# Attention and mixture-of-experts block: the weighted sum of routed rows by matmuls in PSUM, the first four units' maxima over eight banks, and softplus steps on GpSimd

**Profile.** One profiled execution on the slowest core, in us unless ns is written; L12 is line 12 of the kernel. 1 busy time (PEld: TensorE's weight loads), 2 busy tenths in 40 slices (PEclk: granted clock), 3 DMA queues, 4 the chain that ended last, 5 costly groups with the idle time before them and its releaser, 6 DMA issues.

```text
span 182.3 us, 4501 instructions
## 1 busy us (share of the span) xinstructions
PE 161.1 (88%) x1617; PEld 115.6 (63%) x1617; DVE 132.8 (73%) x361; ACT 90.4 (50%) x184; POOL 85.9 (47%) x142
## 2 busy tenths in 40 slices
PE   7989999799999989899998999848999999779900
PEld 2458888555566756566765667626888888468800
DVE  1886977788786697987689976344878887534694
ACT  5696202141277785857654355532667676541000
POOL 6333755495068422488888730000066767670000
PEclk9999999999999999999999999996999999999985
DMA  4992357969003865408228426023255322233933
GB/s 109 367 371 68 116 103 147 127 168 171 2 2 68 186 218 178 146 5 249 77 77 202 146 90 204 32 61 112 63 150 189 114 97 88 88 115 106 372 129 115
DMA packets 20112, 24.73 MB, mean 136 GB/s; under 512 B 3115, under 2 KB 17435, under 8 KB 19963
## 3 DMA queue, kind: packets, MB, share of 16 engines
q1 hardware_dynamic: 17243, 19.17, 38.1%
q0 software_dynamic: 1872, 5.11, 8.0%
q10 hardware_dynamic: 976, 0.17, 0.5%
HBM read 13.04 MB, written 12.12 MB: 138 GB/s over the span
## 4 chain that ended last, share of the span: by engine, by line
PE 72%; DVE 18%; issue 4%; DMA 2%; ACT 2%; POOL 1%
PE ps L1205 10%; PE ps L1151 8%; PE ps L1333 8%; PE ps L1379 6%; PE ps L1284 6%; PE ps L1219 5%; PE ps L1352 4%; PE ps L1161 4%; PE ps L1192 4%; DVE xin L1086 3%; PE ps L1311 3%; PE ps L1368 3%; PE ps L1291 2%; PE ps L1237 2%; DVE top L804 2%
## 5 line engine op out<-in xcount | busy, mean ns | idle before, releaser
L507 POOL DMA_INDIRECT yt<-p_t,token_row x23 | 22.0, 958 | 35.5 <-ACT p_t L710 31.6
L619 ACT ACTIVATE p_t<-ps 128x768 f32<-128x768 f32 x32 | 25.8, 806 | 22.6 <-PE ps L1219 22.6
L1205 PE MATMUL ps<-qk 32*128 32x128 f32 (+1 forms) x256 | 29.6, 348 | 0.0
L1219 PE MATMUL ps<-qk 32*128 32x256 f32 (+1 forms) x256 | 29.5, 347 | 0.0
L1219 PEld LDWEIGHTS ps<-qk 32*128 32x128 f32 x256 | 21.8, 184 | 2.7 <-issue 1.7
L464 POOL TENSOR_SCALAR_AFFINE_SELECT p_t<-p_t 128x512 f32<-128x512 f32 x24 | 15.2, 650 | 17.2 <-ACT p_t L619 17.0
L803 DVE TENSOR_REDUCE top<-ps 128x2 f32<-128x256 f32 x32 | 13.5, 422 | 12.3 <-PE ps L1205 11.8
L804 DVE TENSOR_REDUCE top<-ps 128x2 f32<-128x512 f32 x32 | 21.8, 680 | 0.0
L1205 PEld LDWEIGHTS ps<-qk 32*128 32x128 f32 x256 | 16.7, 185 | 6.8 <-issue 6.8
L501 POOL DMA_INDIRECT xs<-xn,dest x16 | 15.7, 984 | 4.2 <-issue 4.2
L1333 PE MATMUL ps<-w,parts_s 128*128 x92 | 16.4, 322 | 1.4 <-DVE parts_s L1041 1.4
(11 more groups left out here) (179 smaller groups left out, 311.2 us busy)
## 6 DMA issues: line engine op xcount, KB each, us to landing
work<-xs SPq DMA_DIRECT2D x11, 256.0 KB, 2.7
xs<-zero SPq DMA_DIRECT2D x3, 768.0 KB, 4.4
scratch<-work SPq DMA_DIRECT2D x8, 256.0 KB, 4.8
qk<-scratch SPq DMA_DIRECT2D x16, 128.0 KB, 4.3
p_t<-yt SPq DMA_DIRECT2D x4, 512.0 KB, 5.4
w<-in_w SPq DMA_DIRECT2D x1, 1584.0 KB, 9.2
out<-xin SPq DMA_DIRECT2D x4, 256.0 KB, 2.1
flat<-in_w SPq DMA_DIRECT2D x1, 832.0 KB
```

Source lines behind the costliest of these rows:

```text
L507: pool.indirect_dma_start(yt[:, :], bass.IndirectOffsetOnAxis(ap=token_row[:, 2 * n + i:2 * n + i + 1], axis=0), y_s[:, n % YS, i, :], Non ...
L619: act.activation(p_t[:, u % RING, i:i + 2, 0:SPARE], ps[:, 4 + i:6 + i, 0:SPARE], ACT.Exp, scale=HD ** -0.5).then_inc(exp_done, 1)
L1205: mm = pe.matmul(ps[:, i, s * P:s * P + (s + 1) * P], qk[r, b, 0, g, s * P:(s + 1) * P], qk[r, b, 1, g, 0:(s + 1) * P], start=False, stop= ...
L1219: mm = pe.matmul(ps[:, 4 + i, s * SEQ:s * SEQ + (2 - s) * P], qk[r, b, 1, g, s * P:(s + 1) * P], qk[r, b, 0, g, s * P:], start=(s == 0 and ...
```

**Starting point.**

| what | before |
|---|---|
| time, median of 3 (range) | 184.04 us (183.75 to 184.13) |
| the profiled execution: its time, its span | 184.03 us, 182.3 us |
| mean granted TensorE clock, of full speed | 0.974 |
| busy: PE, DVE, ACT, POOL | 161.1, 132.8, 90.4, 85.9 us |
| chain that ended last: PE, DVE | 72%, 18% of the span |
| maxima reduces before the loop (L803, L804), mean of one | 424 ns, 679 ns |
| residual adds of `b_o` on POOL (L527) | 8 of 723 ns, from 38.16 us |
| first `select` on POOL (L464) starts | 49.89 us |
| shared add from PSUM (L1076), mean of one | 689 ns |
| weighted adds at the end (L1086) | 16 of 482 ns |

**Task.**

```python
xn = layernorm(x)                                   # 4 x 256 tokens, 256 wide
# attention: 16 heads of 16, q and k rotated, causal
q, k, v = rope(xn @ Wq + bq), rope(xn @ Wk + bk), xn @ Wv + bv
a = softmax(mask(q @ k.T / 4)) @ v @ Wo + bo
# experts: 8 of 176, two of them per token, and a shared one
s = sqrt(softplus(xn @ gate_w.T))
idx = top_k(s + gate_b, 2)                          # cw = s at the two picked, else 0
y = sum_e cw[:, e] * (silu(xn @ w1[e].T) * (xn @ w3[e].T)) @ w2[e].T
z = (silu(xn @ sw1.T) * (xn @ sw3.T)) @ sw2.T
out = x + a + y + z
```

**Change tried.**

- The weighted sum of the routed rows is made by TensorE. GpSimd multiplies the identity by each of the 16 columns of weights (128x128 diagonals, fp32, in the place of the first sequence's queries and keys). After the last `down`, TensorE multiplies each diagonal by its 128x256 rows from `back` and adds the product to the shared result, which now stays in PSUM bank f for the f-th pair of tiles. VectorE is left with one add of bank and residual per pair.
- The maxima of the first four units run on all four strips in turn, unit after unit in the two halves of PSUM.
- Seven softplus steps move from VectorE to GpSimd, ahead of its constants and residual adds. The reciprocal stays on VectorE, behind the second unit's maxima.

```diff
...
         hp = work[0:HR, words:words + 8 * P].bitcast(FP16).rearrange("p (r m k n t) -> p r m k n t", r=2, m=2, k=2, n=2)
+        weights_on = qk[:, 0, :, :, :].rearrange("p m g t -> p (m g t)").rearrange("p (c q) -> p c q", q=P)
         y_s = p_t[:, 2, :, :].rearrange("p i t -> p (i t)")[:, 0:YS * 2 * DIM].rearrange("p (r n d) -> p r n d", r=YS, n=2)
...
                     engine.wait_ge(ys_read, routed_to(w - 2))
-                else:
-                    engine.wait_ge(y_done, shared_to(w - 2))
...
+            pool.wait_ge(e_done, 1)
+            pool.tensor_scalar(gt[:, 2], gt[:, 1], 1.0, 0.0, ALU.add, ALU.add).then_inc(u_done, 1)
+            pool.wait_ge(u_done, 1)
+            step(pool.tensor_scalar(gt[:, 4], gt[:, 2], -1.0, 0.0, ALU.add, ALU.add))
+            step(pool.tensor_tensor(gt[:, 5], gt[:, 1], gt[:, 4], ALU.subtract))
+            pool.wait_ge(recip_done, 1)
+            step(pool.tensor_tensor(gt[:, 5], gt[:, 5], gt[:, 6], ALU.mult))
+            pool.wait_ge(ln_done, 1)
+            step(pool.tensor_tensor(gt[:, 5], gt[:, 5], gt[:, 3], ALU.add))
+            step(pool.tensor_scalar(gt[:, 7], z[:, :, :], 0.0, 0.0, ALU.max, ALU.add))
+            pool.tensor_tensor(gt[:, 7], gt[:, 7], gt[:, 5], ALU.add).then_inc(plus_done, 1)
             pool.affine_select(out=tri[:, :], in_=ones[:, :], compare_op=ALU.is_ge, fill=0.0, base=-1,
...
             assert sent >= 2 * TILES
+            pool.wait_ge(cw_done, 1)
+            pool.wait_ge(s1_ready, 2 * UNITS_A)
+            pool.wait_ge(s2_ready, 2 * UNITS_A)
+            for c in range(2 * TILES):
+                pool.tensor_scalar(weights_on[:, c, :], id_f[:, :], cw[:, c:c + 1], None, ALU.mult).then_inc(weights_set, 1)
             pool.wait_ge(inverse_done, 1)
...
-            def top_turned(u):
+            def top_turned(u, bank=6):
                     act.wait_ge(tops_in[u % TOPS], 16 * 2 * (u // TOPS))
-                act.activation(top_c[:, u % TOPS, :], ps[0:2 * GH, 6, SPARE:], ACT.Copy).then_inc(topt_done, 1)
+                act.activation(top_c[:, u % TOPS, :], ps[0:2 * GH, bank, SPARE:], ACT.Copy).then_inc(topt_done, 1)
...
             act.activation(spare[:, :], gt[:, 0, 0, 0:1], ACT.Exp, scale=-1.0)
-            top_turned(0)
-            top_turned(1)
+            top_turned(0, GH)
+            top_turned(1, 0)
...
                 h = slice(2 * half, 2 * half + 2)
-                dve.tensor_reduce(top[:, u, 0, h], ps[:, 2 * half:2 * half + 2, 0:P], AX.X, ALU.max)
-                dve.tensor_reduce(top[:, u, 1, h], ps[:, 2 * half:2 * half + 2, P:SPARE], AX.X, ALU.max).then_inc(max_done, 1)
+                lo = 2 * half + (GH * (1 - u % 2) if u < AHEAD else 0)
+                dve.tensor_reduce(top[:, u, 0, h], ps[:, lo:lo + 2, 0:P], AX.X, ALU.max)
+                dve.tensor_reduce(top[:, u, 1, h], ps[:, lo:lo + 2, P:SPARE], AX.X, ALU.max).then_inc(max_done, 1)
...
             dve.scalar_tensor_tensor(gt[:, 0], z[:, :, :], -1.0, z[:, :, :], ALU.mult, ALU.max).then_inc(abs_done, 1)
-            for half in range(2):
-                row_max(0, half)
-            dve.wait_ge(e_done, 1)
-            dve.tensor_scalar(gt[:, 2], gt[:, 1], 1.0, None, ALU.add).then_inc(u_done, 1)
-            row_max(1, 0)
-            dve.wait_ge(u_done, 1)
-            step(dve.tensor_scalar(gt[:, 4], gt[:, 2], -1.0, None, ALU.add))
-            row_max(1, 1)
-            step(dve.tensor_tensor(gt[:, 5], gt[:, 1], gt[:, 4], ALU.subtract))
-            row_max(2, 0)
-            step(dve.reciprocal(gt[:, 6], gt[:, 2]))
-            row_max(2, 1)
-            step(dve.tensor_tensor(gt[:, 5], gt[:, 5], gt[:, 6], ALU.mult))
-            row_max(3, 0)
-            dve.wait_ge(ln_done, 1)
-            step(dve.tensor_tensor(gt[:, 5], gt[:, 5], gt[:, 3], ALU.add))
-            row_max(3, 1)
-            step(dve.scalar_tensor_tensor(gt[:, 7], z[:, :, :], 0.0, gt[:, 5], ALU.max, ALU.add))
+            for u in range(AHEAD):
+                for half in range(2):
+                    row_max(u, half)
+                if u == 1:
+                    dve.wait_ge(u_done, 1)
+                    dve.reciprocal(gt[:, 6], gt[:, 2]).then_inc(recip_done, 1)
...
                     step(dve.tensor_tensor(weighed[:, n * TILES:(n + 1) * TILES, :], gt[:, 14 + n], gt[:, 13], ALU.mult))
-                step(dve.tensor_reduce(cw[:, :], weighed[:, :, :], AX.X, ALU.add))
+                dve.tensor_reduce(cw[:, :], weighed[:, :, :], AX.X, ALU.add).then_inc(cw_done, 1)
...
                 if u == 0:
+                    dve.wait_ge(plus_done, 1)
                     step(dve.tensor_scalar(gt[:, 8], gt[:, 7], 1e-30, None, ALU.max))
...
-            def add_up(w):
-                f = ORDER[w][1]
-                dve.wait_ge(down_ready, w + 1)
-                dve.tensor_tensor(xin[:, 2 * f:2 * f + 2, :], ps[:, 6 + w % 2, :].rearrange("p (n d) -> p n d", n=2),
-                                  xin[:, 2 * f:2 * f + 2, :], ALU.add).then_inc(y_done, 1)
-            def combine(f):
-                dve.wait_ge(y_done, f + 1)
-                dve.wait_ge(back_in[f], 16)
-                for t in (2 * f, 2 * f + 1):
-                    for n in range(2):
-                        c = n * TILES + t
-                        ins = dve.scalar_tensor_tensor(xin[:, t, :], back[:, 2 * t + n, :], cw[:, c:c + 1], xin[:, t, :],
-                                                       ALU.mult, ALU.add)
-                        if n == 0:
-                            step(ins)
-                ins.then_inc(combined, 1)
+            def add_up(f):
+                dve.wait_ge(summed, f + 1)
+                dve.tensor_tensor(xin[:, 2 * f:2 * f + 2, :], ps[:, f, :].rearrange("p (n d) -> p n d", n=2),
+                                  xin[:, 2 * f:2 * f + 2, :], ALU.add).then_inc(combined, 1)
...
                     attended_last(3)
-                if w >= 1 and ORDER[w - 1][0] == SHARED:
-                    add_up(w - 1)
             h_low(UNITS - 1)
-            add_up(UNITS - 2)
-            for f in range(TILES // 2 - 1):
-                combine(f)
-            add_up(UNITS - 1)
-            combine(TILES // 2 - 1)
+            for f in range(TILES // 2):
+                add_up(f)
...
-            def masks(half):
-                for i in (2 * half, 2 * half + 1):
+            def masks(half, first=0):
+                for i in (first + 2 * half, first + 2 * half + 1):
                     pe.matmul(ps[:, i, :].rearrange("p (c t) -> p c t", t=P)[:, 0:3:2, :], id_b[:, :],
...
             pe.wait_ge(stack_in[0], 16 * GH)
+            def unit_maxes(u):
+                b, g = divmod(u, GROUPS)
+                first = GH * (1 - u % 2)
+                for half in range(2):
+                    masks(half, first)
+                for s in range(2):
+                    for i in range(GH):
+                        r = slice(STRIP * i, STRIP * (i + 1))
+                        mm = pe.matmul(ps[:, first + i, s * P:s * P + (s + 1) * P], qk[r, b, 0, g, s * P:(s + 1) * P],
+                                       qk[r, b, 1, g, 0:(s + 1) * P], start=False, stop=True, skip_group_check=True)
+                mm.then_inc(s1_ready, 2)
+            def warm_free(u, times):
+                for _ in range(times):
+                    pe.matmul(ps[:, GH * (1 - u % 2), :], ones[:, :], ones[:, :].unsqueeze(1).to_broadcast([P, GH, P]),
+                              start=True, stop=True)
             for u in range(AHEAD):
-                for half in range(2):
-                    warm(1)
-                    max_free(u, half)
-                    masks(half)
-                    maxes(u, half, 0)
-                    maxes(u, half, 1)
-                if 2 <= u < 4:
-                    top_turn(u - 2)
+                if u >= 2:
+                    pe.wait_ge(topt_done, u - 1)
+                warm_free(u, 2)
+                unit_maxes(u)
+                if 1 <= u < 3:
+                    pe.wait_ge(max_done, 2 * u)
+                    pe.matmul(ps[0:2 * GH, GH * (u % 2), SPARE:], top[:, u - 1, :, :].rearrange("p s i -> p (s i)"), id_f[:, :],
+                              start=True, stop=True, skip_group_check=True).then_inc(topt_ready, 1)
...
                 (kind, n), bank = ORDER[w], 6 + w % 2
-                y_free(pe, w)
+                if kind == ROUTED:
+                    y_free(pe, w)
                 if kind == SHARED:
+                    bank = n
+                    pe.wait_ge(s2_done, PAIRS)
                     pe.wait_ge(at_done, (2, 4, 5, 5)[n])
...
                             mm = pe.matmul(ps[:, bank, i * DIM:(i + 1) * DIM], hp[:, w % 2, m, k, i, :], weight,
-                                           start=(kind == ROUTED and m == 0 and i == 0 and k == 0), stop=(m == 1 and k == 1),
+                                           start=(kind == ROUTED and m == 0 and i == 0 and k == 0), stop=(kind == ROUTED and m == 1 and k == 1),
```

(15 more changed lines are left out.)

**Outcome.** New time over old: 1.0159, so slower.

| what | before | after |
|---|---|---|
| time, median (range) | 183.89 us (182.93 to 184.13) | 185.99 us (185.54 to 187.16) |
| ratio, 95% interval | | 1.0159 (1.0113 to 1.0205) |
| profiled execution: time, span | 184.03, 182.3 us | 187.16, 185.0 us |
| busy PE, DVE, POOL | 161.1, 132.8, 85.9 us | 166.3, 124.0, 97.8 us |

The kernel became slower by 1.1 to 2.1%; the medians lie 2.1 us apart. The profiled execution was the slowest of the four. Its span grew by 2.7 us, and the timelines say where. First the end, in the timeline of the changed kernel (start us, us, engine, line); these rows answer to the earlier trace rows.

The account below looks back on a forecast made before the run. The prediction took TensorE's sum to bound the end and VectorE the maxima ahead of the loop. From 184.04 us, plus 1.4 for the end and minus 0.9 for the earlier loop, it forecast 184.6 us, range 183.5 to 185.5.

Parts of the forecast that it names:

- The end becomes 1.4 us longer: After the last product: 16 fp32 matmuls in 6.9 us, a hand-over and one add, 7.75 us against 6.3 before.
- VectorE becomes the bound of the maxima ahead of the loop: Maxima of the first four units: VectorE at 1.02 us a half replaces TensorE as the bound, 2.04 us a unit.
- 0.5 us of bubbles: In the maxima ahead of the loop: the third and fourth unit wait for a turned maximum and ScalarE's copy.
- The loop therefore starts 0.9 us earlier: Start of the attention loop: near 46.2 us, 0.9 us earlier, a gain the coupled loop should carry to the end.
- GpSimd's adds end near 50 us: GpSimd's residual adds: held until the reciprocal at about 42 us, they end near 50, where its first select stood.
- slack hides this: Early attention loop: GpSimd's later residual adds were expected to cost no time.
- the first term: After the last product: the sum on TensorE and one add make the end 1.4 us longer.

**Why the forecast had the direction and missed the size.**

The main cause of the measured loss is the end. TensorE's weighted sum and the last add take 1.44 us more than VectorE's sixteen weighted adds did, in the span after the last product (11.27 against 9.83 us); with the new end alone the kernel is 1.2% slower (0.8 to 1.6%). The gain that should have paid for part of it, an earlier start of the attention loop, did not come: with the new maxima and softplus alone the time is 1.0009 (0.9964 to 1.0054) of before.

- *The end becomes 1.4 us longer: 16 fp32 matmuls at 0.43 us, then one add.* Right: 6.92 us on the chain of waits against 6.9 forecast. VectorE's busy time fell by 8.8 us (132.8 to 124.0) and the end still grew, since nothing of the sum was put before the last product.
- *VectorE becomes the bound of the maxima ahead of the loop: 2.04 us a unit and 0.5 us of bubbles, done near 46.0.* The bound was right, the terms were not. A half unit took 0.93 us and not 1.02, which gives 7.4 us for 8.2. But VectorE waited 0.46 and 0.63 us for TensorE, and between the units came the reciprocal with 0.54 us, which the sum lacked. The maxima ended at 46.65, 0.7 us later than the sum has it and 1.3 us before the old kernel's 47.99.
- *The loop therefore starts 0.9 us earlier, near 46.2, and carries that to the end.* This step failed: in place of a gain of 0.9 us the front gave, by execution, a loss of 1.26 or a gain of 0.3. Two things were missing from it.
  - A loop that starts with unit 0 also needs unit 0's maxima back beside the queries. Before, TensorE worked until 47.1 and the transfer was there in time. After, TensorE waited 2.50 us for it, because on SyncE's queue it stood behind four strip loads and two stores. With these transfers on ScalarE's queue the loop started at 45.84 in place of 47.13. The Trainium skill's page DMA: Bandwidth & Descriptors (Queues, rings and completion order) has each of the two issuing engines, SyncE and ScalarE, own a row of rings on the same 16 DMA engines, consumed in ring order, with the engines alternating between rows packet by packet. By that rule, a small transfer in another row goes past the waiting loads, and the trace agrees: between 42 and 44 us 14 packets of ScalarE's queue moved among 203 of SyncE's, while on SyncE's queue the same transfer started to move at 45.36.
  - After the pause the granted clock was 0.54 from 47 to 50 us, which made the first unit 1.5 us longer (4.26 against 2.79 us with ten warming matmuls in the pause). Together these turned 0.9 us of gain into 1.26 of loss in the profiled execution. In another execution of the same kernel, in which the transfer landed by 46.67, the clock stayed up and the front gained 0.3 us. The forecast had counted bubbles in the maxima and had not asked what the last and longest one does to the clock.
- *GpSimd's adds end near 50 us, and slack hides this.* The end was right (50.3 us), the slack was not once the loop came early: no wait for GpSimd shows on TensorE, but VectorE beside it was slowed. With the first transfers on ScalarE's queue, three gate steps of VectorE took 1.90 us in place of 0.89, one beside the adds and one beside `select`s that the adds had held back. They were short again once the adds were elsewhere; there the adds stretched eight comparisons from 1.65 to 4.48 us. The old profile had shown it: steps on 64 elements took 0.46, 0.43 and 0.36 us beside the adds (38.16 to 43.65 us), and a step like the last of these took 0.21 behind them. The Trainium skill, SBUF — State Buffer (Who interferes with whom), says that GpSimd shares a port pair with VectorE, which VectorE takes in `tensor_scalar` forms with two-port modes and in operations with two SBUF inputs, but not in reduces. This agrees here: the reduces kept 0.42 and 0.68 us beside the adds.

The rows of the old profile, a step beside the adds and one behind them:

```profile
42.01 0.36 DVE L832 TENSOR_TENSOR gt<-gt 128x64 f32<-128x64 f32 x1
44.92 0.21 DVE L836 TENSOR_TENSOR gt<-gt 128x64 f32<-128x64 f32 x1
```

The forecast was +0.56 us, from +1.4 and -0.9. The traces give +1.44 and, by execution, -0.3 or +1.26 for the front. That the kernel is slower, as forecast, rests on the first term alone. Two things stay open. First, with a lead of 0.3 us the front should leave 1.1 to 1.2 us; the two comparisons say 1.0 to 4.1 (0.55 to 2.2% of 184). About 0.35 us of that lies outside the recorded span: time less span is 2.0 to 2.2 us in the changed kernel and 1.7 to 1.8 in the old one and in each half alone; no run tells why. Second, the clock was lowered at 123 to 128 us, behind the experts' first dependent steps, in the traces of five of the eight runs, the old kernel's among them, and not in the other three. It cost 1.2 to 1.6 us, as much as either part of the change. TensorE's wait ahead of it was the same 2.1 us in all eight, so what decides it is open. That it comes and goes within one kernel too is not in the traces, but the mean clocks of the timed executions suggest it.

**What to carry to other kernels.**

Sixteen fp32 matmuls behind the last product of the engine that ends last cost more than sixteen vector operations on an idle engine did. Such a move should pay only for the part of the sum that can run before that product; no run here tried this. When a stage gets shorter, look for the transfer that its longer form had hidden, and for its place in the issuing queue, then for the pause that TensorE gets and the clock behind it. Work given to GpSimd isn't free of VectorE: where it lands in time decides which VectorE steps on the chain are stretched.

**What the runs showed of the hardware.**

- Pauses of TensorE of 2.50 and 2.25 us ahead of the loop were followed by granted clocks of 0.54 and 0.67 from 47 to 50 us; one of 2.12 us in another execution and one of 1.24 us were followed by 1.00. A pause of 2.1 us at 121 to 125 us was followed by a lowered clock in five traces and by 1.00 in three. So the length of the last pause alone did not decide it.
- GpSimd's fp32 adds of 128x256 (eight in 5.5 us) made VectorE's `tensor_scalar` of 128x128 from fp32 to bf16 2.7 times as long (4.48 against 1.65 us for eight), and left reduces from PSUM alone.
- GpSimd's 16 diagonals of 128x128 took 9.31 us in the changed kernel, 0.58 each, at 116 to 125 us; the forecast had some 5. In the kernel with the new end alone they moved the last product by 0.1 us at most.
